# Routed experts in tiles of two 64-row parts: 48 tiles in place of 63, with a copy of the second part's weights

## The edit

A tile becomes two parts of 64 rows (partitions 0 to 63 and 64 to 127), and each part has its own expert; 95 parts, so 48 tiles, hold any routing. Each part's rows come by a DMA of their own. The w1 and w2 products become two matmuls of 64 output rows each, at `tile_position` (0, 0) and (0, 64). The first part reads its weights from `big` at a register's address; the second reads them from a ring of four copies, made for each tile by VectorE (w1, 128x512) and ScalarE (w2, 128x256). TensorE's step has the w2 product right behind the w1 product. VectorE and ScalarE load the weights' addresses into registers, eight at a time. The table is worked out for two parts to a tile.

```diff
+    PARTS = 2
+    H = P // PARTS
-    NT = (T * TOP + E * (P - 1)) // P
+    NT = -(-((T * TOP + E * (H - 1)) // H) // PARTS)
...
+        def second_weights(engine, j, n):
+            return nc.values_load_multi_w_load_instructions(
+                weights_at[0:1, bass.ds(NT + j, n)], engines=(engine,), min_val=0, max_val=(E - 1) * WE,
+                skip_runtime_bounds_check_because="the table is clamped to the last expert")[1]
...
-            load(first_rows, fill[:, :].unsqueeze(1).to_broadcast([P, E, ROW]), filled_sorted)
+            load(first_rows, fill[0:H, :].unsqueeze(1).to_broadcast([H, E, ROW]), filled_sorted)
...
+            def load_part(q, i, at):
+                sp.dma_start(rows_in[i][q * H:(q + 1) * H, :], sorted_rows[bass.ds(at, H), :]).then_inc(row_in[i], 16)
-            def next_rows(j, i):
-                at = rows_at(j)
+            def next_rows(j, i, at):
                 sp.wait_ge(e_yw, j - RING + 1)
-                sp.dma_start(rows_in[i], sorted_rows[bass.ds(at, P), :]).then_inc(row_in[i], 16)
+                for q in range(ISSUED):
+                    load_part(q, i, at[q][i])
...
             def gate_up(n, k, at):
                 i = k % RING
                 pe.wait_ge(e_xT, n(k + 1))
+                pe.wait_ge(e_w1, n(k + 1))
                 for c in range(KC):
-                    ins = mm(bank[2 + i % 2][:, 0:GU], xe_T[i % 2][:, c, :], big[:, c * GU:][:, bass.ds(at, GU)],
-                             start=(c == 0), stop=(c == KC - 1))
+                    first, last = c == 0, c == KC - 1
+                    mm(bank[2 + i % 2][0:H, 0:GU], xe_T[i % 2][:, c, 0:H], big[:, c * GU:][:, bass.ds(at, GU)],
+                       start=first, stop=last, tile_position=(0, 0))
+                    ins = mm(bank[2 + i % 2][H:P, 0:GU], xe_T[i % 2][:, c, H:P], w1_part[i % COPIES][:, c * GU:(c + 1) * GU],
+                             start=first, stop=last, tile_position=(0, H))
...
-                mm(bank[6 + i % 2][:, 0:D], act_T[i % 2], big[:, KC * GU:][:, bass.ds(at, D)],
-                   start=True, stop=True).then_inc(e_y, 1)
+                pe.wait_ge(e_w2, n(k + 1))
+                mm(bank[6 + i % 2][0:H, 0:D], act_T[i % 2][:, 0:H], big[:, KC * GU:][:, bass.ds(at, D)],
+                   start=True, stop=True, tile_position=(0, 0))
+                mm(bank[6 + i % 2][H:P, 0:D], act_T[i % 2][:, H:P], w2_part[i % COPIES],
+                   start=True, stop=True, tile_position=(0, H)).then_inc(e_y, 1)
...
+                if -first <= i - 2 < last:
+                    down(n, i - 2, w[i - 2], i - 4 >= -first)
                 if i + 2 < last:
                     transposed_in(n, i + 2, arrived)
                 if -first <= i - 1 < last:
                     transposed_act(n, i - 1)
-                if -first <= i - 2 < last:
-                    down(n, i - 2, w[i - 2], i - 4 >= -first)
...
+            def copy_w1(j, i, at):
+                if not early(j, COPIES):
+                    dve.wait_ge(e_gu, j - COPIES + 1)
+                v.tensor_copy(w1_part[i % COPIES], big[:, bass.ds(at, KC * GU)]).then_inc(e_w1, 1)
-            def step(j, i, earlier_out, arrived):
+            def step(j, i, earlier_out, arrived, at=None):
                 within = lambda n: not (isinstance(j, int) and not 0 <= j - n < NT)
                 if within(0):
                     gated(j, i)
+                if at is not None:
+                    copy_w1(j + 2, i + 2, at)
                 if within(1):
                     match_owner(j - 1, (i - 1) % RING, arrived)
                     act_out(j - 1, (i - 1) % RING)
                     sum_matches(j - 1, (i - 1) % RING)
                 if not early(j, 2):
                     weighted(j - 2, (i - 2) % RING, earlier_out)
...
             with dve.Fori(1, ROUNDS) as r:
+                at = second_weights(DVE_ENGINE, r * RING + 4, RING)
                 for i in range(RING):
...
+            def copy_w2(j, i, at):
+                if not early(j, COPIES):
+                    act.wait_ge(e_y, j - COPIES + 1)
+                a.activation(w2_part[i % COPIES], big[:, KC * GU:][:, bass.ds(at, D)], ACT.Copy).then_inc(e_w2, 1)
-            def step(j, i):
+            def step(j, i, at):
                 gate(j, i)
                 if not (isinstance(j, int) and j + 2 >= NT):
                     norm_in(j + 2, (i + 2) % RING)
+                copy_w2(j, i, at)
```

More of the change, by code:

```diff
@@ L22 @@
 U32 = mybir.dt.uint32
-PE_ENGINE, SP_ENGINE = mybir.EngineType.PE, mybir.EngineType.SP
+PE_ENGINE, SP_ENGINE, ACT_ENGINE, DVE_ENGINE = (
+    mybir.EngineType.PE, mybir.EngineType.SP, mybir.EngineType.Activation, mybir.EngineType.DVE)
 P = 128
@@ L59, in decoder_layer @@
     BLK = HG // 4
-    NT = (T * TOP + E * (P - 1)) // P
+    PARTS = 2
+    H = P // PARTS
+    ISSUED = 2
+    NT = -(-((T * TOP + E * (H - 1)) // H) // PARTS)
     ROW = D + 3 * TOP
     RING = 8
-    ROUNDS = NT // RING
-    REST = NT % RING
+    ROUNDS = (NT - 1) // RING
+    REST = NT - ROUNDS * RING
     SCALE = 1.0 / math.sqrt(HD)
@@ L75, in decoder_layer @@
     routed_rows = nc.dram_tensor("routed_rows", [TOP * T, D], F32, kind="Internal").ap()
-    first_rows = sorted_rows.rearrange("(e t) c -> t e c", e=E)[0:P]
+    first_rows = sorted_rows.rearrange("(e t) c -> t e c", e=E)[0:H]
     routed_v = routed_rows.rearrange("(k t p) d -> p t k d", k=TOP, p=P)
@@ L118, in decoder_layer @@
         o_raw = take_v(KC * P).rearrange("p (g m) -> p g m", g=KC)
+        COPIES = 4
+        part_at = lambda at, n: region_v[:, TT * ROW + at:TT * ROW + at + n]
+        w1_part = [part_at(i * KC * GU, KC * GU) for i in range(COPIES)]
+        w2_part = [part_at(COPIES * KC * GU + i * D, D) for i in range(COPIES)]
         region_q = sb("region_q", [P, 4096])
@@ L152, in decoder_layer @@
         picked = region_o[:, 1024:2048].rearrange("p (t k e) -> p t k e", t=TT, k=TOP)
-        spread = region_o[0:NT, 0:3 * NT].rearrange("p (i n) -> p i n", i=3)
+        spread = region_o[0:NT, 0:3 * PARTS * NT].rearrange("p (i q n) -> p i q n", i=3, q=PARTS)
         res = sb("res", [P, TT, D])
@@ L208, in decoder_layer @@
         row_i = sb("row_i", [P, TT, TOP], I32)
[L209 to L215, removed]
+        past = sb("past", [P, PARTS, E])
+        owner, overlap = (sb(n, [P, PARTS]) for n in ("owner", "overlap"))
+        own_of_part = sb("own_of_part", [P, 2, PARTS])
+        own_count, own_base = own_of_part[:, 0], own_of_part[:, 1]
+        own = sb("own", [P, PARTS, E])
+        own_pick = sb("own_pick", [P, 2, PARTS, E])
+        table = sb("table", [P, 3, PARTS])
+        part_id = sb("part_id", [P, PARTS])
+        row_of_part = sb("row_of_part", [P, 1])
+        weights_at = sb("weights_at", [1, NT * PARTS], I32)
+        start_at = sb("start_at", [1, PARTS * NT], I32)
         skipped = sb("skipped", [P, NT])
@@ L253, in decoder_layer @@
         e_match, e_own = sem("e_match"), sem("e_own")
+        e_w1, e_w2 = sem("e_w1"), sem("e_w2")
         e_xt, e_gu, e_at, e_y = sem("e_xt"), sem("e_gu"), sem("e_at"), sem("e_y")
@@ L381, in decoder_layer, with rows_at @@
         CONSTS = 1
+        def rows_at(engine, q, j, n):
+            return nc.values_load_multi_w_load_instructions(
+                start_at[0:1, bass.ds(q * NT + j, n)], engines=(engine,), min_val=0, max_val=E * T - H,
+                skip_runtime_bounds_check_because="a part's first row is clamped to its expert's rows")[1]
+        def second_weights(engine, j, n):
+            return nc.values_load_multi_w_load_instructions(
+                weights_at[0:1, bass.ds(NT + j, n)], engines=(engine,), min_val=0, max_val=(E - 1) * WE,
+                skip_runtime_bounds_check_because="the table is clamped to the last expert")[1]
         block = stack.enter_context(nc.Block())
@@ L420, in _ @@
                 e = end
[L422 to L425, removed]
+            def load_part(q, i, at):
+                sp.dma_start(rows_in[i][q * H:(q + 1) * H, :], sorted_rows[bass.ds(at, H), :]).then_inc(row_in[i], 16)
             sp.wait_ge(*READ[("tables", 0)])
-            first = [rows_at(j) for j in range(RING)]
+            first = [rows_at(SP_ENGINE, q, 0, RING) for q in range(ISSUED)]
             sp.wait_ge(sorted_written, 16 * TT * TOP)
             for j in range(RING):
-                load(rows_in[j], sorted_rows[bass.ds(first[j], P), :], row_in[j])
-            def next_rows(j, i):
-                at = rows_at(j)
+                for q in range(ISSUED):
+                    load_part(q, j, first[q][j])
+            def next_rows(j, i, at):
                 sp.wait_ge(e_yw, j - RING + 1)
-                sp.dma_start(rows_in[i], sorted_rows[bass.ds(at, P), :]).then_inc(row_in[i], 16)
+                for q in range(ISSUED):
+                    load_part(q, i, at[q][i])
             with sp.Fori(1, ROUNDS) as r:
+                at = [rows_at(SP_ENGINE, q, r * RING, RING) for q in range(ISSUED)]
```

(78 more changed lines are left out.)

## The computation

```python
logits = flat.astype(jnp.float32) @ router_w.T          # 1024 x 32 experts
scores = jax.nn.softmax(logits, axis=-1)
topk_w, topk_ids = lax.top_k(scores, K)                 # K = 4
topk_w = topk_w / jnp.sum(topk_w, axis=-1, keepdims=True)
ids = topk_ids.reshape(-1)
sort_idx = jnp.argsort(ids)
xs = jnp.take(flat, sort_idx // K, axis=0)              # 4096 rows, sorted by expert
group_sizes = jnp.bincount(ids, length=E)
gu = lax.ragged_dot(xs, w1, group_sizes)                # w1: 32 x 256 x 256
g, u = jnp.split(gu, 2, axis=-1)
act = jax.nn.silu(g) * u
ys = lax.ragged_dot(act, w2, group_sizes)               # w2: 32 x 128 x 256
y = jnp.zeros((T * K, H)).at[sort_idx].set(ys)
routed = jnp.sum(y.reshape(T, K, H) * topk_w[..., None], axis=1)
shared = jax.nn.silu(flat @ sg) * (flat @ su) @ sd
```

## Baseline

| what | value |
|---|---|
| time, median of 3 runs | 317.96 us |
| profiled execution | 319.31 us, span 317.5 us |
| PE busy | 270.8 us (85%) |
| DVE busy | 212.3 us (67%) |
| ACT busy | 155.4 us (49%) |
| POOL busy | 151.9 us (48%) |
| mean granted TensorE clock | 0.939 |

### Its profile

One profiled execution on the slowest core, in us unless ns is written; L12 is line 12 of the kernel. 1 busy time (PEld: TensorE's weight loads), 2 busy tenths in 40 slices (PEclk: granted clock), 3 DMA queues, 4 the chain that ended last, 5 costly groups with the idle time before them and its releaser, 6 DMA issues.

```text
span 317.5 us, 6812 instructions
## 1 busy us (share of the span) xinstructions
PE 270.8 (85%) x1903; PEld 210.1 (66%) x1904; DVE 212.3 (67%) x726; ACT 155.4 (49%) x512; POOL 151.9 (48%) x200
## 2 busy tenths in 40 slices
PE   4799998859999989895796599999999999990970
PEld 4654487747777767563553388888888888860850
DVE  1588477869998899737069157777777777770480
ACT  2412189699997878630120155555555555520050
POOL 8600004661216146887857126555566665562160
PEclk9999999998999999999579899999999999997695
DMA  7999900000335607483122525544444544202951
GB/s 228 330 348 344 334 20 0 0 0 3 102 123 179 187 14 236 136 301 107 52 86 104 160 61 149 151 135 133 129 137 123 148 137 121 77 1 96 351 177 40
DMA packets 41961, 44.15 MB, mean 139 GB/s; under 512 B 5667, under 2 KB 39759, under 8 KB 41936
## 3 DMA queue, kind: packets, MB, share of 16 engines
q1 hardware_dynamic: 37376, 35.24, 37.4%
q0 software_dynamic: 4560, 8.61, 7.8%
HBM read 29.79 MB, written 18.09 MB: 151 GB/s over the span
## 4 chain that ended last, share of the span: by engine, by line
PE 62%; DVE 11%; POOL 11%; DMA 5%; issue 5%; ACT 2%; SPq 1%; POOLq 0%; DVEq 0%; ACTq 0%
PE bank L735 18%; PE bank L749 8%; POOL sorted_rows L1396 7%; PE bank L508 5%; PE bank L722 5%; PE bank L614 4%; PE bank L625 4%; PE bank L556 2%; PE bank L742 2%; DMA region_q<-in_ctx_dram 2%; PE bank L646 2%; PE bank L809 2%; PE bank L632 1%; SPq L388 1%; POOL region_v L1386 1%
## 5 line engine op out<-in xcount | busy, mean ns | idle before, releaser
L1434 POOL DMA_INDIRECT routed_rows<-region_w,dest x63 | 61.9, 983 | 51.0 <-issue 34.4
L735 PE MATMUL bank<-big,region_q 128*128 x252 | 65.8, 384 | 0.1
L735 PEld LDWEIGHTS bank<-big,region_q 128*128 128x128 f32 x252 | 48.3, 193 | 6.9 <-issue 0.5
L1289 ACT ACTIVATE region_q<-bank,nw 128x128 f32<-128x128 f32 x126 | 39.3, 363 | 12.7 <-PE bank L722 12.5
L1293 ACT ACTIVATE region_q<-bank 128x128 f32<-128x128 f32 x63 | 17.5, 277 | 49.4 <-PE bank L735 49.4
L1105 DVE TENSOR_TENSOR region_q<-bank,region_q 128x128 f32<-128x128 f32 x63 | 18.4, 292 | 32.4 <-ACT region_q L1293 32.4
L749 PE MATMUL bank<-big,region_q 128*128 x126 | 37.9, 382 | 0.3 <-DVE region_q L1108 0.2
L1396 POOL DMA_INDIRECT sorted_rows<-region_v,row_i x32 | 31.4, 982 | 12.7 <-issue 10.0
L1124 DVE TENSOR_SCALAR region_w<-bank,own_of 128x256 f32<-128x256 f32 x63 | 30.1, 477 | 0.0
L722 PE MATMUL bank<-ident,region_q 128*128 128x128 f32 x126 | 24.7, 278 | 3.3 <-DMA region_q<-sorted_rows 3.3
L1359 POOL TENSOR_SCALAR ve<-mv 128x1 f32<-128x1 f32 (+1 forms) x12 | 2.7, 224 | 50.4 <-DVE mv L904 36.7
(11 more groups left out here) (203 smaller groups left out, 556.5 us busy)
## 6 DMA issues: line engine op xcount, KB each, us to landing
region_q<-sorted_rows SPq DMA_DIRECT2D x63, 134.0 KB, 2.1
big<-in_L_ffn_w_dram SPq DMA_DIRECT2D x15, 512.0 KB, 5.0
sorted_rows<-fill SPq DMA_DIRECT2D x1, 4288.0 KB, 23.8
big<-routed_rows SPq DMA_DIRECT2D x8, 512.0 KB, 7.4
big<-in_L_ffn_w_dram SPq DMA_DIRECT2D x3, 1280.0 KB, 12.5
res<-in_x_dram SPq DMA_DIRECT2D x2, 512.0 KB, 4.6
out_dram<-res SPq DMA_DIRECT2D x8, 128.0 KB, 1.7
routed_rows<-region_w,dest POOLq DMA_INDIRECT x63
```

The lines of the kernel that those rows point to most:

```text
L735: ins = mm(bank[2 + i % 2][:, 0:GU], xe_T[i % 2][:, c, :], big[:, c * GU:][:, bass.ds(at, GU)], start=(c == 0), stop=(c == KC - 1))
L1289: ins = a.activation(xe_T[i % 2][:, c, :], bank[i % 2][:, c * P:(c + 1) * P], ACT.Copy, scale=nw[:, c:c + 1])
L1434: g.indirect_dma_start(routed_rows[:, :], bass.IndirectOffsetOnAxis(ap=dest[:, i:i + 1], axis=0), y_e[i], None, bounds_check=last_row, oob ...
```

## A guess before measuring

The prediction took TensorE to bound the expert loop, about 63 x 1.62 = 102 us. After the change, TensorE and VectorE nearly together would set 48 x 1.72 = 83 us, 19 us less, giving 299 us, range 293 to 307.

## Timing with the edit

Change in run time: -3.4%.

The changed kernel takes 308.44 us (median of 4 runs, 306.76 to 309.03), against 318.06 us for the kernel before: a ratio of 0.966, with a 95% interval of 0.962 to 0.970. That is 9.6 us less, half of the 19 us forecast, and 1.4 us above the range. The profiled execution took 306.76 us, the fastest of the four, with a span of 305.0 us.

What follows compares the result with a forecast made beforehand.

Steps and rivals of the forecast that it cites:

- the 19 us forecast: Expert loop: 48 tiles at 1.72 us make 83 us, 19 us less than 102 us.
- the range: Whole kernel after the change: 293 to 307 us, around a forecast of 299 us.
- TensorE bounds the loop, and 63 tiles at 1.62 us make it up: Expert loop before: TensorE always busy, w1 products 1.62 us apart, about 102 us, all on the path to the end.
- Column tiles overlap, so a tile's products take no longer: w1 and w2 products: twice the matmuls, but paired column tiles run together, so TensorE's work per tile stays.
- The rival that the tiles run one after the other: Expert loop: paired column tiles serialize, 2.9 us a tile, 140 us for 48, kernel about 355 us; chance of slower 0.06.
- The 25 ns read from the attention stage: 23 products of 64 columns in column tiles of 32 took 0.57 us, 25 ns each, against some 55 ns untiled.
- A period of 1.65 to 1.8 us, 1.72 as the likeliest: Expert loop after: time per tile, set by TensorE and VectorE nearly together; 48 x 1.72 = 83 us.
- a little for imperfect pairing: Expert loop: allowance for column tiles not pairing perfectly, giving 1.65 to 1.8 us a tile from 1.62.
- VectorE comes close to the period, with the copy at 0.35 to 0.4 us, and sets it nearly together with TensorE: Expert loop: VectorE's 1.23 us a tile plus the copy make about 1.6 us, with address loads on top.
- the row of 0.75 us: Profile row read as an SBUF copy of 1,024 elements a partition, from which 512 should take 0.35 to 0.4 us.
- Table arithmetic, the smaller fill, ScalarE's copy are off the path: Table arithmetic stands beside GpSimd's later-ending scatter, the smaller fill is off the path, ScalarE has half its time free.

## Review

### Why half of the gain did not come

The main cause: TensorE loses 0.30 us in every tile because it goes from column tiles of 64 to the full array for the transposes, and back. Forty-eight tiles make 14.4 us of it, out of the 24.4 us that 15 tiles less at 1.62 us are worth. That leaves 10.0 us. The loop became 8.8 us shorter (104.5 to 95.7 us), and the kernel 9.6 us faster (318.06 to 308.44 us); the other 1.2 us lie where the loop is filled and emptied (it is 3.5 us longer than 48 periods of 1.92 us, and before it was 2.4 longer than 63 of 1.62). Issuing the old kernel's products as column tiles, with nothing else of the change, lengthened its loop by 18.3 us, or 0.29 us for each of 63 tiles. Moving the w2 product between the transposes, so that the tiling changes four times in a step, took the period from 1.92 to 2.23 us and the kernel to 322.5 us. With the weight copies left out, 48 tiles took 308.8 us with column tiles and 294.9 us with full-array products on the same chip, and their loops 95.5 and 82.5 us. With the copies kept, full-array products took only 8.3 us off the changed kernel's loop (95.7 to 87.4 us), because VectorE's and ScalarE's copies and address loads then hold some tiles up.

A border of this kind stands in the profile before as well, in the attention stage, where eight transposes go ahead of 32 products in column tiles of 32. The last transpose is

```profile
122.45 0.27 PE L625 MATMUL bank<-ident,region_v 128*128 128x128 f32 x1
```

and the first column product starts at 122.65 us, 0.20 us later, where the transposes follow one another every 0.11 us. The changed loop has the same 0.20 us from its last transpose to its first column pair. Of the 15 such borders of the attention stage 13 have it, and two are longer.

Point by point:

- **TensorE bounds the loop, and 63 tiles at 1.62 us make it up.** Right, but for 2.4 us at the loop's ends. With 48 tiles, full-array products and no weight copies, most tiles kept their 1.62 us and the kernel took 294.9 us.
- **Column tiles overlap, so a tile's products take no longer.** Right: pairs start within 0.01 us of each other and follow every 0.22 us. The rival that the tiles run one after the other, with 355 us, is out. The 25 ns read from the attention stage for a product in a column tile of 32 is a busy time shared out; by their starts 32 of them come about 15 ns apart, which speaks for the overlap all the more.
- **A period of 1.65 to 1.8 us, 1.72 as the likeliest, with "a little for imperfect pairing".** This is the step that failed. The pairing has no loss; the changes of tiling do, and the sum had no term for them. The period was 1.92 us; 0.20 us more in each of 48 tiles is 9.6 us, and the time was 9.4 us over the forecast. It was luck that the miss was not larger: the 0.10 us added for a pairing loss that does not exist stood in for a third of the 0.30 us, and the period of 1.62 us that is left without it would have given 293.5 us, 15 less than measured. The overlap was read from products inside one run of column products; the cost is on the borders of such a run. In the attention stage a run has 32 products, in the expert loop a pair of borders comes every 1.9 us. The Trainium skill, TensorEngine Tiling (Array Packing), section Key Properties, states it as a rule: "Changing tiling mode (not just tile) drains the TensorE". The traces agree as far as they can show it: a change and the change back cost 0.30 us, and no weights are loaded ahead across them.
- **VectorE comes close to the period, with the copy at 0.35 to 0.4 us, and sets it nearly together with TensorE.** The sizes were nearly right (a copy took 0.42 us, VectorE 1.56 us a tile), although the row of 0.75 us that the copy was worked out from is a TENSOR_SCALAR, a product with a mask, and no copy. That VectorE has a part in the period did not hold in the changed kernel: without copies it took 308.8 us, the same, with a loop of 95.5 us in place of 95.7. It does matter once the tiling no longer changes: with full-array products the loop took 87.4 us with the copies and 82.5 without them.
- **Table arithmetic, the smaller fill, ScalarE's copy are off the path.** Nothing in the traces speaks against it. The kernel without the copies says it for ScalarE's; the other two were not tried by themselves.

### What to carry to other kernels

Before splitting a product into column tiles, count how often TensorE would go between them and full-array work, transposes included, and set against each pair of changes what it cost here, 0.30 us (float32, two column tiles of 64, granted clock 1.00, the level of 2.4 GHz): put products of the same tiling next to one another, as the order w1, w2, transposes does here (two changes in a step, against four at 0.31 us more). Transposes issued as column tiles too, which would leave no change in the step, were not tried. An overlap read from a long run of tiled products gives the price inside the run and says nothing of its borders; read the gap at the border too. Where a busy share is 100% on both sides of a change, compare the spacing of starts, since gaps of 0.1 us don't show in it.

### What was not expected of the hardware

- The cost of a change of tiling and the change back is spread over four places (about 0.10, 0.06, 0.09 and 0.05 us more than the usual spacing), and weight loads are not done ahead across it: the first transpose and its load both start at 226.85 us. Inside column tiles they are: the pair that starts at 226.32 us has its loads of 0.14 us from 226.11 on, while the pair before it streams.
- Loading eight addresses into VectorE's registers takes about 0.6 us once in a ring. In the changed kernel the tiles keep their 1.92 us all the same; in the kernel with full-array products and copies it coincides with a w1 spacing of 2.19 us in place of 1.63.
- GpSimd's scatter averages 1.09 us in the changed loop against 0.98 us before, with the same shape and fewer of them. It had no effect here, and its cause was not sought.
